# Query, key and value projections with the images normalised one by one instead of all together

**Profile.** How to read it: one execution, slowest core, us unless ns; L and a number is a source line. 1 busy time by engine, 2 the same in 40 slices (tenths; PEclk the granted TensorE clock), 3 DMA queues, 4 the chain that set the end, 5 groups by cost and what they waited for, 6 DMA issues and landing times. The chain is left out here.

```text
span 3644.7 us, 68402 instructions
## 1 busy us (share of the span) xinstructions
PE 3320.5 (91%) x25802; PEld 2466.6 (68%) x25802; DVE 1921.8 (53%) x3717; ACT 1528.0 (42%) x3149; POOL 1638.2 (45%) x1269
## 2 busy tenths in 40 slices
PE   5968999999999999999969999999599999999998
PEld 4844666666666565666645656566388888888887
DVE  5133656565666566655634444434455555555554
ACT  2125656565656556544614545455222222222221
POOL 0004546363636454644622334444455555555554
PEclk9977999999999999988979999999699999999999
DMA  4367374646555463724230001111335444544452
GB/s 160 136 168 202 101 193 109 169 129 156 139 154 134 151 154 132 164 64 99 74 84 29 27 27 52 45 36 49 119 103 140 126 124 114 137 124 123 120 133 64
DMA packets 344741, 415.67 MB, mean 114 GB/s; under 512 B 87240, under 2 KB 307640, under 8 KB 339824
## 3 DMA queue, kind: packets, MB, share of 16 engines
q1 hardware_dynamic: 329376, 383.50, 37.1%
q0 software_dynamic: 15040, 27.80, 4.3%
HBM read 287.92 MB, written 151.95 MB: 121 GB/s over the span
## 5 line engine op out<-in xcount | busy, mean ns | idle before, releaser
L1779 POOL TENSOR_TENSOR wr<-stage,wr 128x768 fp32r<-128x768 f32 x228 | 431.7, 1941 | 450.3 <-DVE wr L1890 450.3
L717 POOL TENSOR_TENSOR pr<-ug,wt 128x768 f32<-128x768 f32 (+5 forms) x192 | 243.5, 1268 | 708.6 <-DMA ug<-us 359.5
L1831 PE MATMUL pd<-wr,hr 128*128 128x384 f32 x2736 | 517.9, 337 | 12.1 <-DVE yo L1911 12.1
L1819 PE MATMUL pu<-xb,wr 128*128 128x512 f32 x2052 | 518.1, 397 | 1.4 <-DVE xb L1903 1.4
L1831 PEld LDWEIGHTS pd<-wr,hr 128*128 128x128 f32 x2736 | 485.1, 188 | 37.0 <-issue 19.0
L1871 ACT ACTIVATE hs<-pu,b1e 128x512 f32<-128x512 f32 x228 | 157.4, 691 | 661.6 <-PE pu L1819 661.6
L1819 PEld LDWEIGHTS pu<-xb,wr 128*128 128x128 f32 x2052 | 380.5, 189 | 72.1 <-DVE xb L1903 1.8
L872 ACT ACTIVATE pt<-ptp 128x512 f32<-128x512 f32 x512 | 274.9, 588 | 356.6 <-PE ptp L611 356.3
L756 DVE CUSTOM_DVE_ANT_0 pr<-ps_s,pr 128x1024 f32<-128x1024 f32 x256 | 312.9, 1224 | 186.1 <-PE ps_s L598 176.8
L713 POOL TENSOR_TENSOR pr<-ug,wt 128x32 f32<-128x32 f32 (+5 forms) x192 | 245.2, 1277 | 272.6 <-PE rtp L626 271.5
L1927 DVE CAST hr<-hs 128x512 fp32r<-128x512 f32 x228 | 175.8, 771 | 329.7 <-ACT hs L1871 329.6
(11 more groups left out here) (232 smaller groups left out, 5518.6 us busy)
## 6 DMA issues: line engine op xcount, KB each, us to landing
stage<-in_w SPq DMA_DIRECT2D x456, 192.0 KB, 2.6
ug<-us SPq DMA_DIRECT2D x1024, 60.0 KB, 2.2
us<-kk SPq DMA_DIRECT2D x96, 480.0 KB, 2.5
xg<-blank SPq DMA_DIRECT2D x132, 196.0 KB, 3.0
tvx<-tve SPq DMA_DIRECT2D x120, 192.0 KB, 3.3
xr<-xg SPq DMA_DIRECT2D x19, 784.0 KB, 4.4
qg<-qs SPq DMA_DIRECT2D x128, 96.0 KB, 2.8
us<-pt SPq DMA_DIRECT2D x16, 480.0 KB, 2.8
```

The source lines that it names most:

```text
L1779: pool.tensor_tensor(wr[:, LO, j % WRING], stage[:, j % SRING], wr[:, HI, j % WRING].bitcast(F32), ALU.subtract).then_inc(w_lo, 1)
L1819: mm = pe.matmul(pu[:, j % RING, :], wr[:, a, j % WRING, c, :], xb[:, i % 2, b, c, :], start=(n == 0), stop=(n == 3 * CT - 1))
L1831: mm = pe.matmul(pd[:, t, 0:C], hr[:, a, j % RING, t * P:(t + 1) * P], wr[:, b, j % WRING, CT:2 * CT, :], start=(q == 0 and n == 0), stop= ...
```

**Old kernel.**

| what | before |
| --- | --- |
| time, median of 3 runs | 3655.56 us (3643.94 to 3658.68) |
| time of the profiled execution | 3646.46 us |
| its span | 3644.7 us |
| TensorE matmuls busy | 3320.5 us, 91% of the span |
| VectorE busy | 1921.8 us, 53% |
| ScalarE busy | 1528.0 us, 42% |
| GpSimd busy | 1638.2 us, 45% |
| mean granted clock of TensorE | 0.958 of full |

**Task.**

```python
x = x + _L0_conv_ref(_gn(x), w_qkv, ...)      # x: (4, 384, 32, 32); then layer 1 (attention, experts)

def _gn(v, G=32, eps=1e-5):                   # one mean and variance per image and group of 12 channels
    g = v.reshape(B_, G, C_ // G, H_, W_)
    m = jnp.mean(g, axis=(2, 3, 4), keepdims=True)
    s = jnp.var(g, axis=(2, 3, 4), keepdims=True)
    return ((g - m) / jnp.sqrt(s + eps)).reshape(v.shape)

def _L0_conv_ref(x, w_qkv, ...):
    xt = x.reshape(b, c, n).transpose(0, 2, 1)
    qkv = (xt @ w_qkv).reshape(b, n, 3, HEADS, hd).transpose(2, 0, 3, 1, 4)
    q = qkv[0] * scale
    k = qkv[1]
    v = qkv[2]
    ...                                       # attention over each image with relative tables, projection
```

**Modification.** The projections of queries and keys go image by image, in 24 pieces (image, part, 128 channels) of two blocks of 512 tokens, each stored by one transfer of 512 KB from a ring of four buffers. Image 0 is loaded before the weights, normalised and split alone, and the weights are split by thirds after it. The statistics, group sums, normalisation and split of image b + 1 are put between the evictions of image b on VectorE and ScalarE, and its two group products between image b's pieces on TensorE. The copies of the value table, one head at a time, are issued between the stores. The products of the values are unchanged. Shortened diff:

```diff
-        st = s.sb("st", [PIECE, 2, T // 2])
+        ST = 4
+        st = s.sb("st", [PIECE, ST, N])
...
+        PIECES = [(b, part, m) for b in range(B) for m in range(CT) for part in range(2)]
+        NQK = 2 * len(PIECES)
+        STEPS = 3 * CT + 5
...
+                sp.dma_start(xc[:, :, 0, :], x[0].rearrange("(p t) n -> p t n", t=CT)).then_inc(x_in[0], 16)
                 sp.dma_start(w, w_qkv.rearrange("(p t) n -> p t n", t=CT)).then_inc(w_in, 16)
-                for b in range(B):
+                for b in range(1, B):
                     sp.dma_start(xc[:, :, b, :], x[b].rearrange("(p t) n -> p t n", t=CT)).then_inc(x_in[b], 16)
...
+                def widen_table(h):
+                    lo = WW - 1 - MAXD
                     sp.dma_start(tve[h, :, lo:lo + SPAN, :], tv[h]).then_inc(ext_out, 16)
                     sp.dma_start(tve[h, :, 0:lo, :], tv[h, :, 0:1, :].broadcast_to([SPAN, lo, HD])).then_inc(ext_out, 16)
                     sp.dma_start(tve[h, :, lo + SPAN:EXT, :],
                                  tv[h, :, SPAN - 1:SPAN, :].broadcast_to([SPAN, EXT - lo - SPAN, HD])).then_inc(ext_out, 16)
...
-                for i, (part, m) in enumerate(PIECES):
+                for i, (b, part, m) in enumerate(PIECES):
                     dst = (qs if part == 0 else ks).rearrange("h d n -> (h d) n")
-                    for half in range(2):
-                        sp.wait_ge(copied_act, (2 * i + half + 1) * NB // 4)
-                        sp.wait_ge(copied_dve, (2 * i + half + 1) * NB // 4)
-                        sp.dma_start(dst[m * PIECE:(m + 1) * PIECE, half * T // 2:(half + 1) * T // 2], st[:, half, :]
-                                     ).then_inc(stored[half], 16)
+                    sp.wait_ge(copied_act, i + 1)
+                    sp.wait_ge(copied_dve, i + 1)
+                    sp.dma_start(dst[m * PIECE:(m + 1) * PIECE, b * N:(b + 1) * N], st[:, i % ST, :]).then_inc(stored[i % ST], 16)
+                    if i % 2 == 0 and i // 2 < HEADS:
+                        widen_table(i // 2)
...
-                pool.wait_ge(stat_step, 3 * CT * B + 5)
-                pool.tensor_tensor(rstd[:], rstd[:], mhalf[:, 0:B], ALU.pow).then_inc(powed, 1)
+                for b in range(B):
+                    pool.wait_ge(stat_step, STEPS * (b + 1))
+                    pool.tensor_tensor(rstd[:, b:b + 1], rstd[:, b:b + 1], mhalf[:, 0:1], ALU.pow).then_inc(powed, 1)
...
-                dve.wait_ge(w_hi, 1)
-                dve.tensor_tensor(wr[:, 1], w, wr[:, 0].bitcast(F32), ALU.subtract).then_inc(w_lo, 1)
-                n = 0
-                for b in range(B):
+                n = [0]
+                def step(ins):
+                    ins.then_inc(stat_step, 1)
+                    n[0] += 1
+                def gather(b):
                     dve.wait_ge(x_in[b], 16)
                     for t in range(CT):
                         for k in range(2):
-                            dve.bn_stats(stats[:, t, b, k, :], xc[:, t, b, k * 512:(k + 1) * 512]).then_inc(stat_step, 1)
-                            n += 1
-                for b in range(B):
+                            step(dve.bn_stats(stats[:, t, b, k, :], xc[:, t, b, k * 512:(k + 1) * 512]))
+                    dve.wait_ge(stat_step, n[0])
                     for t in range(CT):
-                        dve.wait_ge(stat_step, 2 * CT * B)
-                        dve.bn_aggr(mv[:, t, b, :], stats[:, t, b].rearrange("p k s -> p (k s)")).then_inc(stat_step, 1)
-                        n += 1
-                dve.wait_ge(sums, 1)
-                dve.tensor_copy(mean[:], pg[:, 0, 0:B]).then_inc(stat_step, 1)
-                n += 1
-                dve.wait_ge(stat_step, n)
-                dve.tensor_tensor(dev[:], mv[:, :, :, 0], mean[:].rearrange("p (o b) -> p o b", o=1).broadcast_to([P, CT, B]),
-                                  ALU.subtract).then_inc(stat_step, 1)
-                n += 1
-                dve.wait_ge(stat_step, n)
-                dve.tensor_tensor(dev[:], dev[:], dev[:], ALU.mult).then_inc(stat_step, 1)
-                n += 1
-                dve.wait_ge(stat_step, n)
-                dve.tensor_tensor(var[:], mv[:, :, :, 1], dev[:], ALU.add).then_inc(stat_step, 1)
-                n += 1
-                dve.wait_ge(sums, 2)
-                dve.tensor_scalar(rstd[:], pg[:, 1, 0:B], 1e-5, None, ALU.add).then_inc(stat_step, 1)
-                dve.wait_ge(powed, 1)
+                        step(dve.bn_aggr(mv[:, t, b, :], stats[:, t, b].rearrange("p k s -> p (k s)")))
+                def deviations(b):
+                    dve.wait_ge(sums, 2 * b + 1)
+                    step(dve.tensor_copy(mean[:, b:b + 1], pg[:, 0, b:b + 1]))
+                    dve.wait_ge(stat_step, n[0])
+                    step(dve.tensor_tensor(dev[:, :, b], mv[:, :, b, 0], mean[:, b:b + 1].broadcast_to([P, CT]), ALU.subtract))
+                    dve.wait_ge(stat_step, n[0])
+                    step(dve.tensor_tensor(dev[:, :, b], dev[:, :, b], dev[:, :, b], ALU.mult))
+                    dve.wait_ge(stat_step, n[0])
+                    step(dve.tensor_tensor(var[:, :, b], mv[:, :, b, 1], dev[:, :, b], ALU.add))
+                def normalise(b):
+                    dve.wait_ge(sums, 2 * b + 2)
+                    step(dve.tensor_scalar(rstd[:, b:b + 1], pg[:, 1, b:b + 1], 1e-5, None, ALU.add))
+                    dve.wait_ge(powed, b + 1)
+                    for t in range(CT):
+                        dve.tensor_scalar(xc[:, t, b, :], xc[:, t, b, :], mean[:, b:b + 1], rstd[:, b:b + 1],
+                                          ALU.subtract, ALU.mult).then_inc(normed, 1)
...
+                def copy_out(j):
+                    i = j // 2
+                    dve.wait_ge(prod, j + 1)
+                    if j == 1:
+                        dve.wait_ge(blank_out, 16)
+                    if i >= ST:
+                        dve.wait_ge(stored[i % ST], 16 * (i // ST))
+                    dve.tensor_scalar(st[:, i % ST, 512:N], pq[0:PIECE, j % 4, :], SCALE if PIECES[i][1] == 0 else 1.0, None,
+                                      ALU.mult).then_inc(copied_dve, 1)
+                gather(0)
+                deviations(0)
+                normalise(0)
+                low(0)
+                for t in range(CT):
+                    dve.wait_ge(w_hi, t + 1)
+                    dve.tensor_tensor(wr[:, 1, t], w[:, t], wr[:, 0, t].bitcast(F32), ALU.subtract).then_inc(w_lo, 1)
                 for b in range(B):
-                    for t in range(CT):
-                        dve.tensor_scalar(xc[:, t, b, :], xc[:, t, b, :], mean[:, b:b + 1], rstd[:, b:b + 1],
-                                          ALU.subtract, ALU.mult).then_inc(normed, 1)
-                    if b >= 1:
-                        low(b - 1)
-                low(B - 1)
-                for i, (part, m) in enumerate(PIECES):
-                    for nb in range(1, NB, 2):
-                        j = i * NB + nb
-                        dve.wait_ge(prod, j + 1)
-                        if j == 1:
-                            dve.wait_ge(blank_out, 16)
-                        if i >= 1:
-                            dve.wait_ge(stored[nb * 2 // NB], 16 * i)
-                        dve.tensor_scalar(st[:, nb * 2 // NB, nb * 512 % (T // 2):nb * 512 % (T // 2) + 512], pq[0:PIECE, j % 4, :],
-                                          SCALE if part == 0 else 1.0, None, ALU.mult).then_inc(copied_dve, 1)
+                    for i in range(2 * CT):
+                        copy_out(2 * (b * 2 * CT + i) + 1)
+                        if b + 1 < B and i < 4:
+                            (gather, deviations, normalise, low)[i](b + 1)
...
-                act.wait_ge(w_in, 16)
-                act.activation(wr[:, 0], w, ACT.Copy).then_inc(w_hi, 1)
-                for b in range(B):
+                def high(b):
                     for t in range(CT):
                         act.wait_ge(normed, CT * b + t + 1)
                         act.activation(xh[:, t, b, :], xc[:, t, b, :], ACT.Copy).then_inc(split_hi, 1)
-                for i, (part, m) in enumerate(PIECES):
-                    for nb in range(0, NB, 2):
-                        j = i * NB + nb
-                        act.wait_ge(prod, j + 1)
-                        if j == 0:
-                            act.wait_ge(blank_out, 16)
-                        if i >= 1:
-                            act.wait_ge(stored[nb * 2 // NB], 16 * i)
-                        act.activation(st[:, nb * 2 // NB, nb * 512 % (T // 2):nb * 512 % (T // 2) + 512], pq[0:PIECE, j % 4, :], ACT.Copy,
-                                       scale=SCALE if part == 0 else 1.0).then_inc(copied_act, 1)
+                def copy_out(j):
+                    i = j // 2
+                    act.wait_ge(prod, j + 1)
+                    if j == 0:
+                        act.wait_ge(blank_out, 16)
+                    if i >= ST:
```

(89 more changed lines are left out.)

**Estimate beforehand.** TensorE was taken to set the first stage's end, almost never idle from its first projection until the values begin. Earlier start 19.5, plus 3 us recovered, minus 10 for group sums, gave 12.5 us gained: 3643 us, range 3628 to 3656.

**Outcome.** The edit hardly moved the run time (-0.49%).

| what | before | after |
| --- | --- | --- |
| time, median of 8 runs each | 3657.12 us (3643.94 to 3664.79) | 3639.39 us (3631.13 to 3644.10) |
| ratio, with its 95% interval | | 0.9951 (0.9932 to 0.9971) |
| span of the profiled execution | 3644.7 us | 3638.4 us |
| first projection of queries | 43.99 us | 24.60 us |
| first product of the values | 146.97 us | 131.65 us |

The account below looks back on a forecast made before the run.

Parts of the forecast that it names:

- The start: First stage: TensorE's first projection starts near 24.5 us instead of 43.99, after image 0 alone, 19.5 us earlier.
- the chain to the power: Before the first projection: from the group sums to the end of the power, 5.1 us (30.92 to 35.98 in old trace).
- 7 us of normalising and converting: Before the first projection: one normalised tile, three conversions of 1.05 us and three thirds of the 3.08 us weight conversion.
- Earlier pieces: Queries and keys stretch: 7 of 103 us lost to slow beginning and VectorE waits; 3 us back, next images split early.
- The stops: Three images' group sums in TensorE's stream: two products at 1.1 us each plus 1 us waiting, 3.2 an image, 10 lost.
- The sum: Whole kernel: 19.5 + 3 - 10 = 12.5 us gained, 0.3%.
- The rival that TensorE falls back to its slow beginning after each stop: Queries and keys: 7 us more after each wait between images; whole gain goes, about 3664 us; no separate chance given.
- The rival that VectorE's evictions come late behind the statistics: Queries and keys: late VectorE evictions take the whole gain, time about 3664 us; no separate chance given.

**Why the prediction was right.**

**The main cause.** TensorE sets the end of the first function, and it starts its projections after one image's statistics, normalisation and split instead of four images'. The first projection came at 24.60 us instead of 43.99. Run by itself, the first function takes 191.17 us instead of 206.64: 15.5 us, against 17.9 us (10.6 to 24.9) by the timed runs of the whole kernels. With the statistics of all four images put back ahead of the first projection, all else as changed, the first projection is at 41.94 us, and the attention starts 6.2 us sooner than before instead of 15.9. Of the 17.3 us from 24.60 to 41.94, 11.0 are the statistics of three more images and 5.1 VectorE's waits for their loads.

**The start: right.** I had put it at 24.5 us, from the image's arrival (8.5, measured 8.73), a quarter of the statistics (3.6, measured 3.66), the chain to the power (5.1, measured 4.5 from 12.92 to 17.46) and 7 us of normalising and converting (measured 7.1 from 17.50 to 24.60). These four links add to 24.2 and not to 24.5; between the statistics and the first group sum lie another 0.5 us (12.39 to 12.92) that none of them holds, so the close agreement owes a little to links that were off both ways. What made it readable is that each link had a duration in the old trace.

**Earlier pieces: right in kind, in part by luck in size.** The forecast was that 7 us of the stretch of queries and keys are lost to a slow beginning and to waits for VectorE, and that ordering the pieces by image gives 3 of them back, since the next images are split ahead of need. The 7 us came from counting 90 products in a window of 20 us, which takes in products cut by its ends. At the steady pace of 4.08 us for 18 products the 432 need 97.9 us, and the loss was 5.1 of 103.0: 2.5 at the first twelve products (5.25 us from 43.99 to 49.24, where the steady pace takes 2.72) and 2.5 in later waits, the longest 1.75 us for an eviction that VectorE made late behind its splitting. These waits are gone in the changed kernel: after its start TensorE's products wait for nothing but the statistics. The beginning is 0.4 us shorter too (4.89 us from 24.60 to 29.49), which was not forecast. That makes 2.9 us. No row gave the 3.

**The stops: right in kind, too dear.** I charged 3.2 us an image, 10 us in all, for TensorE's group sums between the pieces. The evictions show 2.3 us at each image, 6.9 in all. With these stops the stretch is 107.1 us, and with the statistics of all images put ahead of the first projection it is 99.4: 7.7 us, of which 0.7 is a longer beginning (twelve products in 4.89 us, against 4.17 us from 41.94 to 46.11) and not a stop. The term was mis-sized because I took 1.1 us for each of the two products, between the old 1.41 and a guess at running speed, and 1 us for the wait; the trace has 0.83, 0.72 and 0.66.

**The sum.** 19.5 + 3 - 10 = 12.5 was forecast; 19.4 + 2.9 - 6.9 + 0.6 = 15.9 came (the terms as rounded add to 16.0). So the sum came out 3.4 us short, nearly all of it from the stops. The 0.6 us was not forecast and is not shown to be the change's: it lies in the wait for the attention's first loads, which took 20.55 us in the changed kernel, 21.16 before and between 20.62 and 21.15 in the runs with one part undone or alone.

**The rival that TensorE falls back to its slow beginning after each stop: no.** I had put it at 7 us a stop, which was too dear: the whole slow beginning cost 2.5 us in the old trace, so three of them would have taken some 7.5 us and not the whole gain. And it did not come. After the wait of 0.66 us three products took 0.93 us (90.07), as against 1.62 us for the first three of the stretch. The Trainium skill, "TensorE: Matmul & The Clock Gate", section "What's actually happening", says that an idle array is clocked at 1.2 GHz and that activity brings 2.4 GHz. The lengths of the products agree with it (766 ns at most, against a median of 389). The granted clock does not: the profile's row for 24.60 to 27.00 us reads 1.00, the level of 2.4 GHz, though six products take up 2.4 us there, where the steady pace needs 1.4. What makes the beginning slow therefore stays open.

**The rival that VectorE's evictions come late behind the statistics: no.** An eviction by VectorE does start late behind them (89.24, 4.56 us after the one at 84.68 instead of 4.08), but TensorE's only waits are those for the statistics, three times, 2.0 us in all.

**What does not carry it.** With the weights loaded and split first, as before, and all else as changed, 13.5 of the 15.9 us remain (3638.69 us, 14.3 us under the kernel before): an early image 0 mostly trades places with the weights, which are then last to arrive. With the 24 smaller stores and the spread table copies as its only change, the kernel before took 3654.19 us, a ratio of 1.0003 (0.9988 to 1.0017).

**What stays open.** Whether a few of the 15.5 us are given back in the later functions. The timed gain may be as little as 10.6 us, which would be 5 us given back, or as much as 24.9, which would be more gained. One profile of each kernel cannot tell, since executions of these two kernels differ by 13 and 21 us. The other runs point to nothing being given back, without showing it: with the weights first the attention starts 13.5 us sooner and the timed gain is 14.3 us (9.5 to 19.0), with all statistics first it is 6.2 and 2.6 (-3.3 to 8.0). No run tells apart what the order by image and the ring of four buffers bring without the early start.

**What to carry to other kernels.**

Where a stage begins with a reduction over all the data and the bounding engine waits for it, see whether the reduction is by parts (here by image); if so, the bounding engine can start after one part, and the rest hides among its evictions. Charge the change for what it puts into the bounding engine's own stream: here 2.3 us a part, against 17.3 us by which the start is earlier than with all statistics ahead. Moving loads about brings little when the thing moved back is needed for the same first product: here putting image 0 ahead of the weights was worth 2.4 of the 15.9 us.

**What the runs showed of the hardware.**

The inputs land one after the other: with image 0 first and the weights second on one queue, VectorE found image 0 at 8.86, image 1 at 16.80, image 2 at 20.64 and image 3 at 24.91 us, about 4 us a load of 1.5 MB where an image follows an image (3.84 and 4.27). Statistics over all images are thus bounded by the loads as well (they ended at 28.57 us, not at 8.86 + 4 x 3.66 = 23.5), while in the changed kernel the statistics of the later images wait for no load: those of image 1 begin at 31.68 us, behind an eviction.
